# Four GNN layers: the one-hots of eight slots made by one comparison of two inputs, not by eight comparisons with a number each

## What was changed

The eight comparisons of a group, each of `iota_n` (column numbers) with one number per partition, become one comparison over 8 x 128 columns, whose two inputs are `iota_n` repeated for each slot and `drel` (the targets) repeated over the columns. Both are f32 in SBUF, as is the result. The function is called in layers 0, 1 and 2, 52 times in each; the one-hots of layer 3 have a line of their own and stay.

```diff
             def onehots(g, b):
 
-                for j in range(SG):
-                    last = V.tensor_scalar(oh[:, b, j, :], iota_n[:], drel[:, bass.ds(g * SG + j, 1)], None, ALU.is_equal)
-                last.then_inc(s("oh"), 1)
+                V.tensor_tensor(oh[:, b], iota_n[:].unsqueeze(1).broadcast_to([P, SG, P]), drel[:, g * SG:(g + 1) * SG].unsqueeze(2).broadcast_to([P, SG, P]),
+                                ALU.is_equal).then_inc(s("oh"), 1)
```

## The program it belongs to

```python
# x: (3125, 64), src and dst: (50000,), dst sorted
h = relu(layernorm(x))                       # ahead of each layer
# layer 0: a row of h @ weight[type] for each edge
out0 = segment_sum((h[src] @ weight[etypes]), dst)
# layer 1: mean of neighbours
agg = segment_sum(h[src], dst); cnt = segment_sum(1, dst)
out1 = elu(agg / max(cnt, 1) @ W_l.T + b_l + h @ W_r.T)
# layer 2: an edge MLP
m = silu(concat(h[src], h[dst], edge_attr) @ w1 + b1) @ w2 + b2
agg = segment_sum(m, dst)
# layer 3: attention over edges, softmax by target, segment_sum
```

## Where the time went without the edit

| | before |
|---|---|
| median time | 2144.81 us |
| profiled execution | 2148.76 us, span 2147.0 us |
| GpSimd busy | 1445.5 us (67%) |
| TensorE busy | 1520.3 us (71%) |
| VectorE busy | 1134.8 us (53%), 264.2 us of it the one-hots of L786 |
| gathers L583 with `tile_idx0` and `tile_idx1` | 1061, mean 965 ns |
| chain that ended last | GpSimd 61%, issue 20% |

### Profiler output for the unedited kernel

How to read it: one execution, slowest core, us unless ns; L and a number is a source line. 1 busy time by engine, 2 the same in 40 slices (tenths; PEclk the granted TensorE clock), 3 DMA queues, 4 the chain that set the end, 5 groups by cost and what they waited for, 6 DMA issues and landing times.

```text
span 2147.0 us, 29077 instructions
## 1 busy us (share of the span) xinstructions
PE 1520.3 (71%) x8443; PEld 1354.3 (63%) x8443; DVE 1134.8 (53%) x3525; ACT 486.8 (23%) x1153; POOL 1445.5 (67%) x1509
## 2 busy tenths in 40 slices
PE   6575333333679999976889888988867667656683
PEld 3244333333579898976788878888735456656583
DVE  6785111111588889755333333333456774465687
ACT  4100000000088888802101010001231211111110
POOL 4777777777377777761777777777057777777740
PEclk9865555555578999867555555555658775556686
DMA  8623131322111111112333333233074332322220
GB/s 277 207 76 105 26 104 30 81 46 55 26 36 46 47 42 47 42 22 51 63 68 67 63 64 71 63 63 65 8 262 118 86 83 78 81 76 77 67 64 15
DMA packets 159873, 159.35 MB, mean 74 GB/s; under 512 B 108362, under 2 KB 111994, under 8 KB 158749
## 3 DMA queue, kind: packets, MB, share of 16 engines
q1 hardware_dynamic: 111372, 89.07, 14.6%
q0 software_dynamic: 48352, 68.42, 13.5%
HBM read 118.71 MB, written 46.06 MB: 77 GB/s over the span
## 4 chain that ended last, share of the span: by engine, by line
POOL 61%; issue 20%; PE 7%; DMA 5%; DVE 5%; SPq 1%; ACT 0%; POOLq 0%; DVEq 0%; ACTq 0%
POOL flat L583 61%; DMA table<-flat 2%; PE ps L1392 2%; DMA flat<-table,flat 2%; PE ps L1345 1%; PE ps L1645 1%; PE ps L1357 1%; PE ps L1320 1%; PE ps L1329 1%; DVE var L665 0%; PE ps L1515 0%; DVE ohT L802 0%; DVE uvT L658 0%; DVE mean L656 0%; DVE flat L808 0%
## 5 line engine op out<-in xcount | busy, mean ns | idle before, releaser
L583 POOL DMA_INDIRECT flat<-table,flat x1061 | 1024.2, 965 | 406.0 <-issue 322.2
L786 DVE TENSOR_SCALAR oh<-iota_n,drel 128x128 f32<-128x128 f32 x1248 | 264.2, 301 | 514.7 <-PE ps L1392 322.0
L1392 PE MATMUL ps<-flat,oh 128*128 x1664 | 310.6, 365 | 284.7 <-DMA flat<-table,flat 245.5
L1392 PEld LDWEIGHTS ps<-flat,oh 128*128 128x128 f32 x1664 | 295.0, 276 | 310.6 <-issue 308.9
L583 POOL DMA_INDIRECT flat<-table,tile_idx x359 | 348.1, 970 | 112.0 <-issue 109.1
L1357 PE MATMUL ps<-msg,oh 128*128 128x64 f32 x832 | 189.4, 423 | 57.7 <-ACT msg L1213 57.6
L1370 PE MATMUL ps<-uvT,flat 128*128 128x192 bf16 x2200 | 214.7, 266 | 16.2 <-ACT flat L1195 15.2
L1357 PEld LDWEIGHTS ps<-msg,oh 128*128 128x128 f32 x832 | 180.3, 329 | 66.4 <-issue 66.4
L1370 PEld LDWEIGHTS ps<-uvT,flat 128*128 128x128 bf16 x2200 | 206.9, 108 | 23.0 <-issue 15.9
L1515 PEld LDWEIGHTS ps<-uvT,ohT 128*128 128x128 f32 x832 | 196.5, 324 | 17.9
L826 DVE TENSOR_SCALAR flat<-flat,iota_node 128x512 bf16<-128x512 f32 x330 | 188.1, 570 | 10.9
(11 more groups left out here) (320 smaller groups left out, 1427.0 us busy)
## 6 DMA issues: line engine op xcount, KB each, us to landing
table<-flat SPq DMA_DIRECT2D x52, 512.0 KB, 4.7
drow<-slot_node SPq DMA_DIRECT2D x104, 256.0 KB, 3.5
flat<-table,flat POOLq DMA_INDIRECT x1061, 2.5
flat<-edge_attr_by_slot SPq DMA_DIRECT2D x52, 128.0 KB, 3.8
edge_attr_padded<-edge_attr SPq DMA_DIRECT2D x1, 6250.0 KB
flat<-table,tile_idx POOLq DMA_INDIRECT x359, 2.5
flat<-tile_source SPq DMA_DIRECT2D x22, 256.0 KB, 3.2
edge_attr_by_slot<-flat SPq DMA_DIRECT2D x2, 2048.0 KB, 6.9
```

The lines of the kernel that those rows point to most:

```text
L583: nc.gpsimd.indirect_dma_start(dest(t % PLACES), None, table, at_).then_inc(tile_gat[k % TRING], 16)
L786: last = V.tensor_scalar(oh[:, b, j, :], iota_n[:], drel[:, bass.ds(g * SG + j, 1)], None, ALU.is_equal)
L1392: last = T.matmul(acc[:, bass.ds(n[j] * pitch + shift, width)], oh[:, b % 2, j, :], got[:, bass.ds(place[j], width)], start=False, stop=Tr ...
```

## A guess before measuring

GpSimd's gathers were taken to bound the kernel, with VectorE's saving off the path. Gather holds of 13 + 23 = 36 us, less about 10 us of today's short holds, gave 26 us more: 2171 us, range 2146 to 2225.

## Measured

The edit cost 1.2% of the run time.

The changed kernel took 2174.67 us (median of nine runs, 2165.03 to 2178.9), against 2148.41 us for the kernel before, run beside it. The ratio is 1.0124, with a 95% interval of 1.0104 to 1.0144: about 27 us slower. The profiled execution took 2180.44 us, with a span of 2178.6 us.

The account below looks back on a forecast made before the run.

Parts of the forecast that it names:

- GpSimd bounds the kernel where the change acts, and VectorE's saving is off the path: First three layers: GpSimd issues gathers back to back; VectorE's saving, 0.44 us a group, 69 us over 156 groups, misses the end.
- The new comparison costs 1.22 us: One-hots of a group: one comparison over 1024 columns takes 1.22 us, replacing eight that overlap to 1.66 us.
- A long instruction with two inputs holds a gather to its end: Gathers starting under a running VectorE instruction wait until it ends; under one of 1.89 us, a gather took 1.52 us more.
- the VectorE instruction in flight: Whatever VectorE instruction runs at one moment near a gather's start; the gather was said to wait until it is over.
- In the steady groups, 1.22 us nearly fits between two gathers: First and third layer: one-hots start just behind a gather, pitch 1.25 us; 0.12 us each for some 110 groups, 13 us.
- Where the phase is free: Second layer and first dozen groups: even phase gives half of 1.22 us; 0.5 us taken for 46 groups, 23 us.
- Today's short holds: Gathers behind the eight short comparisons: their existing waits, about 10 us in all, were subtracted from the added cost.
- The way to the other side: Strongest case for a gain: locked phase always spares the gathers and today's holds vanish, 2136 us; faster had chance 0.12.

## Review

### Why the prediction was right, and where two of its terms were off

The cause of the slowdown is this: the new comparison reads two tensors in SBUF for 1.23 us, and an indirect gather that comes to a certain moment near its start in that time waits until the comparison ends. Within each of the first three layers GpSimd begins nearly every gather 0.30 us after the last one ended, and these gathers set the length of the layers, so each wait is added to the kernel. The waits behind the one-hots grew from 8.3 to 41.9 us, the gathers' busy time by 32.8 us and the span by 31.6 us. With one comparison as long that writes as many columns, but reads one tensor and also writes its sum (and so leaves out the targets of seven slots in eight), the waits were 0.1 us and the kernel took 2141.34 us, against 2174.67 us with the change. In the kernel before, 28 gathers met an instruction with two tensors of which one lay in PSUM, and none was held.

- **GpSimd bounds the kernel where the change acts, and VectorE's saving is off the path: right.** The one-hots' busy time fell by 73.5 us and none of it reached the end. GpSimd's time between gathers was 431.5 us, 431.3 before, and its waits for TensorE's sums were 0.9 us before and 0.3 us after, so nothing was to be won there. The prediction said that TensorE waits for rows and not for one-hots, and named lines that do not show TensorE; by the trace before it waited 245.5 us for rows and 37.6 us for one-hots in layers 0 and 1, and 292.5 and 23.2 us after. Holding the eight comparisons back by 0.6 us in the kernel before changed nothing either (ratio 1.0007).
- **The new comparison costs 1.22 us, read from another operation with two inputs and 1024 columns: right,** it took 1.22 us.
- **A long instruction with two inputs holds a gather to its end: right.** It was read from one place in the trace before, where a gather under a multiplication of 1.89 us took 2.46 us and ended 0.82 us behind it. The prediction also said that the short ones owe their small cost to their length. Cut into eight, the comparison with two inputs took 2160.07 us, so length makes most of the difference. But the wording was too wide, "the VectorE instruction in flight": the run with one tensor input shows that a long instruction need not hold anything, while a plain comparison over 1024 bf16 columns with one tensor held 73 of the 74 gathers that came upon it.
- **In the steady groups, 1.22 us nearly fits between two gathers: right in mechanism and near in sum.** The prediction took 0.12 us each for 110 groups, 13 us, though its own description, 40 groups of layer 0 and 52 of layer 2, gives 92. Measured were 3.7 + 10.1 = 13.8 us, for the 88 comparisons after 200 us in layer 0 and in layer 2: 0.16 us each. 58 of these comparisons began within 0.22 us behind a gather's start. That the gathers set the rhythm of TensorE's sums, on which VectorE starts, is a likely reason and was not tested. With the start moved by 0.6 us the kernel took 2219.3 us.
- **Where the phase is free, 0.5 us for 46 groups, 23 us: two sizes off, and they partly cancelled.** These are 64 groups by the prediction's own description, the 52 of layer 1 and a dozen of layer 0, not 46; and they cost 18.1 + 10.0 = 28.1 us, 0.43 us each over 66 comparisons. The phase wasn't even there: 36 of layer 1's comparisons began 0.4 to 0.6 us behind a gather, for 0.25 to 0.41 us each, and ten of layer 0's first 15 over 0.95 us behind, for 0.83 to 0.97 us.
- **Today's short holds, about 10 us to be saved: measured 8.3 us.** The sum was 36 - 10 = 26 us; the parts measured in one trace give 41.9 - 8.3 = 33.6 us, and the ratio over all runs, 1.0124, about 27 us. The forecast time of 2171 us lies within 4 us of the 2174.67 us measured, and part of that is luck: with the group counts of its own description the same prices give 92 x 0.12 + 64 x 0.5 - 10 = 33 us, as much as the trace shows and 6 us more than the medians do.
- **The way to the other side** asked that every comparison fall into the gap and that today's holds vanish, for 2136 us. 65 of the 154 comparisons began up to 0.22 us behind a gather's start and cost at most 0.08 us each, and most others paid. The forecast time without holds, 2136 us against 2144.81 us, was nearly right (less the prediction's own 10 us it would be 2135): with one tensor input the kernel took 2141.34 us against 2149.88 us.

The Trainium skill, on the page "SBUF — State Buffer" under "Who interferes with whom", says that a VectorE instruction with two SBUF inputs contends with a GpSimd instruction that reads SBUF, because the second input comes through the read interface that the two engines share, and that one with at most one SBUF input outside the 2-port modes does not contend. Both halves agree with this case: 41.9 us of holds with two inputs, 0.1 us with one and its sum written out, each over 1024 columns. No trace here shows in which mode an instruction ran, nor that it is the gather's reading of SBUF that has to wait.

### What to carry to other kernels

Where GpSimd's gathers set the pace, count what VectorE's instructions do to them before what they save on VectorE: an instruction with two SBUF tensors may hold a gather for nearly all of its length (1.02 of 1.23 us here), while a reduction of 0.69 us and a comparison against one number per partition with the sum written out, of 1.28 us, held none. Don't take a single input as a safe sign: in the kernel before, one plain comparison over 1024 bf16 columns against one number per partition held 73 of the 74 gathers that came upon it. Look in the trace at gathers that start while the form in question runs. One instruction in place of eight isn't free even if it is shorter in all (1.23 us against 1.66 us), when the eight let a gather in between them. If a long one can't be avoided, look at where in the gathers' rhythm it starts: the same comparison cost nothing at 0.11 us behind a gather's start and 1.02 us at 1.17 us.

### What the runs showed that I had not expected

- The hold is a straight line. It was the comparison's distance behind the gather ahead, less 0.16 us, for 107 comparisons, each to within 0.025 us. With a pitch of 1.25 us and a length of 1.23 us, this puts the gather's critical moment 0.14 us behind its start. Yet comparisons that began 0.02 to 0.14 us behind a gather's start didn't hold that gather, though they were running by then. Which engine takes what at which moment in those 0.14 us, the trace doesn't show, and it stays open.
- Short comparisons with two tensor inputs held gathers for 16.8 us, short ones with one for 8.3 us, though bursts of eight last nearly the same, 1.71 us against 1.66 us. The run with two inputs was 9.7 us slower than the kernel before. In the profiled executions, 12.9 us apart, 5.9 us lie in the gathers' busy time and 6.2 us in waits of GpSimd for TensorE's sums, 7.1 us against 0.9 us. Why TensorE was later there is not known.
- The kernel before had about 9 us to give: with the comparison that reads one tensor and writes its sum, and no holds from the one-hots to speak of, it took 2141.34 us beside 2149.88 us. The comparison with one number per partition thus isn't harmless in its short form, though the long form that writes its sum is. The long form without the sum was not run.
